# GpSimd's residual addition in four operations a batch and its decay masks in four of 512 columns a chunk

**Profiler page.** The page is one execution under the profiler, slowest core; times in us unless marked ns, Lnnn a source line. Parts: engine busy times, 40 slices in busy tenths (PEclk is TensorE's granted clock), DMA queues, the critical chain, the costliest instruction groups (busy, mean ns, idle before and its releaser), DMA issues.

```text
span 1217.8 us, 30182 instructions
## 1 busy us (share of the span) xinstructions
PE 1136.8 (93%) x10448; PEld 847.4 (70%) x10448; DVE 994.8 (82%) x2518; ACT 804.2 (66%) x1500; POOL 605.8 (50%) x531
## 2 busy tenths in 40 slices
PE   7788999999999999999999999999999999987797
PEld 5556677777777677777687777767777777766554
DVE  5857788788879888888889887988879887877786
ACT  2224786678766777778677876777567776677632
POOL 4643367326734475436642673446541673330376
PEclk9899999999999999999999999999999999999999
DMA  7122305510353014500531034301541023252003
GB/s 233 45 43 79 71 1 136 134 37 27 95 113 99 27 54 97 152 6 27 139 108 60 27 84 117 106 23 33 119 121 46 27 79 84 75 160 101 24 24 140
DMA packets 101813, 96.55 MB, mean 79 GB/s; under 512 B 17341, under 2 KB 76992, under 8 KB 100896
## 3 DMA queue, kind: packets, MB, share of 16 engines
q1 hardware_dynamic: 92912, 76.42, 21.7%
q0 software_dynamic: 6528, 17.57, 6.4%
q10 hardware_dynamic: 2224, 0.62, 0.2%
HBM read 71.49 MB, written 27.26 MB: 81 GB/s over the span
## 4 chain that ended last, share of the span: by engine, by line
PE 65%; DVE 16%; issue 9%; ACT 4%; DMA 2%; POOL 1%; SPq 1%; DVEq 0%; POOLq 0%; ACTq 0%
PE pm L563 29%; PE pt L768 12%; PE ps L563 8%; PE po L787 8%; DVE T L1427 3%; PE ps L819 2%; ACT PT L985 1%; DVE PT L1433 1%; PE pt L563 1%; DVE zt L1389 1%; PE po L794 1%; DVE xc L1412 1%; DVE ti L1368 1%; DMA q_st<-q_d 1%; DVE L L1265 1%
## 5 line engine op out<-in xcount | busy, mean ns | idle before, releaser
L1023 ACT ACTIVATE T<-T,nmx 128x512 f32<-128x512 f32 x512 | 365.2, 723 | 108.9 <-DVE nmx L1427 105.5
L1427 DVE CUSTOM_DVE_ANT_0 T<-ps,am 128x512 f32<-128x512 f32 x512 | 349.0, 686 | 96.9 <-PE ps L563 94.0
L768 PE MATMUL pt<-ident,T 128*128 128x128 f32 x2048 | 309.5, 274 | 15.4 <-ACT PT L985 14.2
L768 PEld LDWEIGHTS pt<-ident,T 128*128 128x128 f32 x2048 | 246.7, 141 | 94.6 <-issue 38.2
L563 PE MATMUL ps<-k_st,q_st 128*128 128x512 f32 x512 | 259.0, 506 | 2.2 <-DMA q_st<-q_d 1.7
L985 ACT COPY PT<-pt 128x512 f32<-128x512 f32 x352 | 202.3, 575 | 3.8 <-PE pt L768 3.7
L1515 POOL TENSOR_TENSOR dmask<-triu,dA 128x1024 fp32r<-128x1024 f32 x64 | 131.9, 2129 | 47.4 <-DVE dA L1225 47.4
L787 PE MATMUL po<-PT,va 128*17 128x128 f32 x4096 | 137.0, 274 | 9.7 <-issue 5.0
L787 PEld LDWEIGHTS po<-PT,va 128*17 128x17 f32 x4096 | 102.4, 97 | 33.2 <-issue 32.0
L1490 POOL TENSOR_TENSOR xc<-xc,ygT 128x512 f32<-128x512 f32 x90 | 119.4, 1326 | 7.5
L563 PEld LDWEIGHTS ps<-k_st,q_st 128*128 128x128 f32 x512 | 96.8, 189 | 31.5 <-issue 26.8
(11 more groups left out here) (232 smaller groups left out, 2009.0 us busy)
## 6 DMA issues: line engine op xcount, KB each, us to landing
k_st<-k_d SPq DMA_DIRECT2D x256, 64.0 KB, 2.2
q_st<-q_d SPq DMA_DIRECT2D x256, 64.0 KB, 2.4
am<-in_mask SPq DMA_DIRECT2D x8, 1024.0 KB, 5.4
k_d<-kp SPq DMA_DIRECT2D x32, 256.0 KB, 2.6
am<-in_adj POOLq DMA_DIRECT2D x8, 1024.0 KB, 9.4
q_d<-qp SPq DMA_DIRECT2D x128, 64.0 KB, 1.6
xio<-in_x SPq DMA_DIRECT2D x8, 512.0 KB, 4.1
xio<-in_ctxT SPq DMA_DIRECT2D x8, 512.0 KB, 4.7
```

What stands on the lines that cost most here:

```text
L768: ins = pe.transpose(pt[u % 2][:, kt * P:(kt + 1) * P], T[:, u % RING, kt * P:(kt + 1) * P], ident[:, :])
L1023: act.activation(T[:, u % RING, :], T[:, u % RING, :], ACT.Exp, bias=nmx[:, u % RING:u % RING + 1], scale=-1.0).then_inc(sems["probs"], 1)
L1427: dve.tensor_tensor_reduce(T[:, u % RING, :], ps[(a * UNITS + u) % S_BANKS][:, :], ams[a % 2][:, qt, :], -1.0, 3e38, ALU.add, ALU.min, nmx ...
```

**Timings so far.**

| what | value |
|---|---|
| time, median of 3 runs (lowest to highest) | 1223.69 us (1221.44 to 1224.51) |
| the profiled execution, its own time | 1219.6 us |
| its span in the profile | 1217.8 us |
| mean granted TensorE clock | 0.991 |
| TensorE busy (matmuls) | 1136.8 us, 93% |
| VectorE busy | 994.8 us, 82% |
| ScalarE busy | 804.2 us, 66% |
| GpSimd busy | 605.8 us, 50%, 531 instructions |
| GpSimd's share of the chain of work that ended last | 1% |

**Reference program.**

```python
def _L0_attn_ref(x, ...):                 # x is the layer norm of the input
    xn = (x - mu) * rsqrt(var + EPS) * ln_w + ln_b
    return x + _mamba2(xn, ...)
# inside _mamba2, for each row k of the sequence and each of 8 heads:
    decay = exp(dtk * A)
    h = h * decay[:, :, None, None] + dtk[:, :, None, None] * xk[..., None] * Bk[:, None, None, :]
    y = einsum('bhpn,bn->bhp', h, Ck)
...
x = x + _L0_attn_ref(_layernorm(x), ...)
x = x + _L0_xattn_ref(_layernorm(x), ctx_1024, ctx_1024, adj, mask, ...)
x = x + _L0_ffn_ref(_layernorm(x), ...)
```

**Modification.** The residual addition becomes four operations of 256 columns, one for each row block, each waiting for its own block of the layer norm; its semaphore counts four a batch, and VectorE waits for block c in place of waiting once a batch. The masks of a chunk become four products of 512 columns, ordered by half of the heads (j) and then by high and low; each half waits for TensorE's reading of the same half of the chunk before, and TensorE's stage `seg` j waits for two products of its own half. The slots of the stages stay as they are.

```diff
-  ... ln_x=C, residual=1,
-  ... decay_mask=2 * C, L=2 * C,
+  ... ln_x=C, residual=C,
+  ... decay_mask=4 * C, L=2 * C,
...
   # sync: before load_x(b + 1)
-  sp.wait_ge(sems["residual"], at("residual", b, 1))
+  sp.wait_ge(sems["residual"], at("residual", b, C))
...
   # tensor: seg
-  pe.wait_ge(sems["decay_mask"], at("decay_mask", b, 2 * (c + 1)))
   j = stg[1]
+  pe.wait_ge(sems["decay_mask"], at("decay_mask", b, 4 * c + 2 * (j + 1)))
...
   # vector: x1
-  if c == 0:
-      dve.wait_ge(sems["residual"], at("residual", b, 1))
+  dve.wait_ge(sems["residual"], at("residual", b, c + 1))
...
   # gpsimd: ln2r
-  pool.wait_ge(sems["ln_x"], at("ln_x", b, C))
-  pool.tensor_tensor(xr[:, :, :], x_in[:, :, :], xr[:, :, :], ALU.add).then_inc(sems["residual"], 1)
+  for c in range(C):
+      pool.wait_ge(sems["ln_x"], at("ln_x", b, c + 1))
+      pool.tensor_tensor(xr[:, c, :], x_in[:, c, :], xr[:, c, :], ALU.add).then_inc(sems["residual"], 1)
...
   # gpsimd: dmask
-  last = latest([("seg", j, c - 1 if c else C - 1) for j in range(2)], b if c else b - 1)
-  pool.wait_ge(full(last, b if c else b - 1), full_at(last, b if c else b - 1))
-  for hl in range(2):
-      pool.tensor_tensor(dmask[:, hl, :, :], triu[:, :]....broadcast_to([P, NH, P]),
-                         dA2[:, hl, c, :]....broadcast_to([P, NH, P]), ALU.mult).then_inc(sems["decay_mask"], 1)
+  for j in range(2):
+      last, of = ("seg", j, c - 1 if c else C - 1), b if c else b - 1
+      pool.wait_ge(full(last, of), full_at(last, of))
+      hs = slice(NH // 2 * j, NH // 2 * (j + 1))
+      for hl in range(2):
+          pool.tensor_tensor(dmask[:, hl, hs, :], triu[:, :]....broadcast_to([P, NH // 2, P]),
+                             dA2[:, hl, c, hs]....broadcast_to([P, NH // 2, P]), ALU.mult).then_inc(sems["decay_mask"], 1)
```

More of the change, by code:

```diff
@@ L362, in build @@
             pre_copied=CT,
-            x_loaded=16, ctx_loaded=16, mask_loaded0=16, mask_loaded1=16, stats=C, mean_var=C, var_eps=2, rstd=1, normed=C, ln_x=C, residual=1,
-            conv_pool=0, tap_product=0, conv_dve=0, tanh=CT, silu=CT, z_tanh=C, dt_step=12, dt_exp=1, dt_series=2, dt_ready=4, gram_masked=C, decay_mask=2 * C, L=2 * C,
+            x_loaded=16, ctx_loaded=16, mask_loaded0=16, mask_loaded1=16, stats=C, mean_var=C, var_eps=2, rstd=1, normed=C, ln_x=C, residual=C,
+            conv_pool=0, tap_product=0, conv_dve=0, tanh=CT, silu=CT, z_tanh=C, dt_step=12, dt_exp=1, dt_series=2, dt_ready=4, gram_masked=C, decay_mask=4 * C, L=2 * C,
             weights=C, x_dt=C, x_decayed=C - 1, x_D=C, y_inter=C - 1, y_gated=C, sumsq=C, meansq=C, gate_rstd=C, state_decayed=C - 2,
@@ L1510, in m @@
                         pool.wait_ge(sems["dt_ready"], at("dt_ready", b, 4))
-                        last = latest([("seg", j, c - 1 if c else C - 1) for j in range(2)], b if c else b - 1)
-                        pool.wait_ge(full(last, b if c else b - 1), full_at(last, b if c else b - 1))
-                        for hl in range(2):
-                            pool.tensor_tensor(dmask[:, hl, :, :], triu[:, :].rearrange("p (o i) -> p o i", o=1).broadcast_to([P, NH, P]),
-                                               dA2[:, hl, c, :].bitcast(F32).rearrange("p (h o) -> p h o", o=1).broadcast_to([P, NH, P]), ALU.mult).then_inc(sems["decay_mask"], 1)
+                        for j in range(2):
[3 more added lines that the diff above has]
+                            for hl in range(2):
+                                pool.tensor_tensor(dmask[:, hl, hs, :], triu[:, :].rearrange("p (o i) -> p o i", o=1).broadcast_to([P, NH // 2, P]),
+                                                   dA2[:, hl, c, hs].bitcast(F32).rearrange("p (h o) -> p h o", o=1).broadcast_to([P, NH // 2, P]), ALU.mult).then_inc(sems["decay_mask"], 1)
                     if k == "gx":
```

**After the run.** About level: a run takes 0.22% less time than it did.

The changed kernel took 1220.73 us (median of 22 runs, 1217.54 to 1225.67), the kernel before 1223.79 us (22 runs, 1220.79 to 1226.28). The ratio is 0.9978, with a 95% interval of 0.9969 to 0.9986: faster by about 2.7 us, a small gain that the measurement separates from none.

What follows compares the result with a forecast made beforehand. The prediction took TensorE, busy 93% of the span, to bound the kernel. About 0.5 us lost through VectorE's waits against perhaps half of 1.2 us of mask waits summed to 0 within 1 us: 1223.7 us, between 1220 and 1228 us.

Steps and rivals of the forecast that it cites:

- The change can only matter where TensorE, or VectorE behind it, waits for GpSimd: Whole kernel: TensorE is busy 93% of the span; GpSimd, busy 50%, holds 1% of the last-ending chain of waits.
- Earlier halves of the masks give back up to 1.2 us of TensorE's waits: At the masks TensorE waited 1.2 us in 6 cases, the most that can return; perhaps half of it does.
- GpSimd does up to 25 us more, inside its idle time: On GpSimd, split masks cost 13.5 us more and residual additions up to 12 us, within 612 us of idle time.
- The 14 waits for GpSimd on VectorE grow by about 0.2 us each, 3 us in all, of which 0.5 us reaches the end: VectorE's waits after masks, 3.9 us for L1535's product and 1.9 us for L1553's root, grow; about 0.5 us reaches the end.
- The sum is 0 within 1 us: Whole kernel: about 0.5 us lost through VectorE's waits, against 1.2 us of mask waits of which perhaps half returns.
- the likeliest case, no change: Whole kernel stays within 0.3% of the time before, chance 0.75.

**Why the prediction was wrong.**

The main cause of the measured outcome: once in each of seven batches VectorE's gating product `yg`, whose transposes TensorE computes next for the mixer, began while GpSimd's residual addition of 1024 columns ran, and was held until it ended, 2.55 to 2.62 us in place of 0.69. ScalarE waited 10.7 us for it in these seven cases, and TensorE 6.4 of its 8.7 us. With pieces of 256 columns the hold ended with the piece in progress, and TensorE's waits for `yg` fell to 2.3 us. With the addition alone split the kernel took 1217.02 us against 1224.23 us (ratio 0.9947, 0.9927 to 0.9968); with the masks alone split it took 1225.79 us (ratio 1.0015, 0.9999 to 1.0032). The gain belongs to the addition, and the masks give part of it back (0.9978, 0.9969 to 0.9986, with both). Where the waits of before were kept and only the addition cut in four, the ratio was 0.9944, so it is the length of one operation and not the earlier start.

Point by point:

- *The change can only matter where TensorE, or VectorE behind it, waits for GpSimd.* This step failed. It looked for GpSimd's influence in waits for its semaphores alone, and so allowed the addition no gain but an earlier start. A held operation shows no wait for a semaphore: its time stands as VectorE's busy time, and the wait that follows is put down to VectorE. That cost was in the trace of before, as `yg` with a median of 693 and a maximum of 2619 ns, and as TensorE's wait for it, 8.7 us in 13 cases. The step put 0 in the sum for a term that was worth 6 to 7 us with the addition alone.
- *Earlier halves of the masks give back up to 1.2 us of TensorE's waits.* They gave nothing; the waits of the weight loads rose from 1.2 to 3.3 us, and the matmuls behind them waited 1.6 us at the same places. In the schedule TensorE reads the second half first, for chunks 1 and 2 of every batch but the first, and the semaphore counts in order, so it waits for all four products (`pe` is TensorE's slot, and the lower one comes first):

```python
("seg", 0, 1): {"pe": -356, ...}, ("seg", 1, 1): {"pe": -370, ...},
("seg", 0, 2): {"pe": -105, ...}, ("seg", 1, 2): {"pe": -106, ...},
```

- *GpSimd does up to 25 us more, inside its idle time.* It did 16.3 us more: masks 10.9 (13.5 forecast), additions 6.8 (at most 12). Both sizes were means in which some operations were lengthened: 1170 ns for 512 columns, of 1042 to 1512, and 986 for 256 columns, of 717 to 1721. The median piece of the masks took 1040 ns, that of the addition 740.
- *The 14 waits for GpSimd on VectorE grow by about 0.2 us each, 3 us in all, of which 0.5 us reaches the end.* The direction was right, the size and the cause were not. The seven old waits of VectorE's `x1` for the reciprocal root stayed at 0.3 us each, and seven new ones came, of 2.6 us each, 20.3 us in all; the waits for GpSimd's product rose from 3.9 to 7.4 us, nearly all by one wait of 3.2 us. The masks are not their cause: with the masks alone split the wait for the root was 2.2 us, with the addition alone 18.2, with the addition in two 15.1. They come at the batches' edges where `yg` is held for less time: VectorE is through sooner, and GpSimd's pieces take longer (3.28 us for four against 2.41 for one), so VectorE now stands before the root. In VectorE's order the copy that TensorE needs next is behind this wait, and TensorE's waits for the copy rose from 1.7 to 6.8 us (5.3 with the addition alone, 1.8 with the addition in two, 1.7 with the masks alone).
- *The sum is 0 within 1 us.* It was -2.7 us (ratio 0.9978). The time lay inside the range, but the likeliest case, no change, was wrong by more than the interval allows. That the sum came so near to 0 is luck: a gain of 6.5 us that it did not have, and a loss of 3.8 us by the masks, put at nearly nothing, offset each other in part.

Why the whole change gains less than the addition alone can be followed through a batch. The table counts from the first product `pm<-x,Bt` at the batch's edge and says by how much each kernel is ahead of the kernel before at three later points of TensorE's work, in us, each the median of five batches (the second to the sixth; the kernel before is there at 4.48, 13.86 and 35.01 us).

| split | ahead at the transposes of `yg` | at the product with the copy that waits behind the root | at the 300th matmul | the last, times 7 | gain by the measured ratio |
|---|---|---|---|---|---|
| both (the change) | 0.79 | 0.11 | 0.38 | 2.7 | 2.7 |
| addition alone, in four | 1.07 | 0.65 | 0.92 | 6.4 | 6.5 |
| addition alone, in four, waits of before | 1.07 | 0.65 | 0.93 | 6.5 | 6.9 |
| addition alone, in two | 1.08 | 0.91 | 1.09 | 7.6 | 7.2 |
| masks alone | -0.28 | -0.28 | -0.28 | -2.0 | -1.8 |

With the masks split too, GpSimd's addition starts about 0.3 us later against `yg`, at 0.05 us before it in place of 0.34. `yg` is then held through nearly a whole piece, 1.23 us against 0.94, and TensorE's reading of the masks waits 0.25 us: 0.28 us lost at the first point. The root comes later as well, and TensorE's wait for the copy behind it is 0.86 us a batch against 0.59: 0.26 us more lost by the second. Seven times the lead at the last point agrees with each of the five measured gains to within 0.4 us, less than half the width of their intervals.

The Trainium skill, page "SBUF — State Buffer", section "Who interferes with whom", states that a VectorE instruction with two SBUF inputs contends with a GpSimd instruction that reads SBUF, and that one with at most one SBUF input, outside the two-port modes, does not contend. The same page, section "SBUF: two separate sides", states that whichever of the two starts first keeps the shared ports for its whole instruction. The traces agree: `yg` ended about 0.55 us behind the GpSimd addition in progress, for additions of 2.40, 1.30 and 0.73 us, and 71 copies from PSUM that began while GpSimd worked kept to their 0.68 to 0.69 us. That the ports are what holds it was not tested on its own; the runs show the hold and its length.

What stays open: the loss behind the root was followed in the traces, but no run moved the root or the copy to test it. An addition moved to a place where VectorE works from PSUM was not tried.

**What to carry to other kernels.**

An engine off the critical path, half idle, can still cost time through the length of its single operations, so look for operations of VectorE whose maximum is far above their median and see what GpSimd runs beside them. Cut the GpSimd operation that they meet, no finer than needed: two pieces did as well here as four. What the pieces cost GpSimd can come back where another engine waits for what stands behind them, as the root did here, so follow the engine that was freed to its next wait. Leave alone those that nothing runs into, and before splitting a producer, look in which order its consumer reads the pieces.

**What the runs showed of the hardware.**

- A VectorE product of two SBUF operands, 0.69 us alone, ended about 0.55 us after the GpSimd addition during which it started, whatever that addition's length (2.40, 1.30 or 0.73 us). Behind a mask product of GpSimd (1.89 us in the kernel before, 1.03 us in pieces) it was the same 0.55 us.
- The hold is mutual. The GpSimd addition that follows the one in progress, and starts while `yg` is still running, took longer: 1188 ns in place of 728 with pieces of 256 columns, 1748 in place of 1295 with 512, about 0.45 us each. In the trace of before GpSimd's next instruction there was a DMA issue, and no addition shows it, but a mask product that began during a held `yg` of the first batch took 2337 ns where the shortest take 1890.
- VectorE's copies of 512 columns out of PSUM were not held: 160 of them took 679 to 693 ns in the kernel before, 71 of these begun while a GpSimd product or addition ran.
- The hold is recorded as part of the held operation, and counts as busy: VectorE's busy time fell by 8.6 us (994.8 to 986.2) with no instruction of it changed. `yg` alone fell by 10 us (36.4 to 26.4 us); the others together rose by about 1 us.
